# Shared network of a mixture-of-experts layer: the product of silu and up written twice by VectorE, and the rounding step taken off ScalarE

## The edit

ScalarE's step `hidden_high` (a copy that rounds the product to the high part) is gone with its semaphore. `hidden` on VectorE issues the multiplication twice: first into the high buffer, which rounds it, then in full over silu's result. It signals once, after the second. The wait for `h_used` (the down matmuls of chunk n - 2 have read the high buffer) moves from ScalarE's copy to a place ahead of VectorE's first multiplication. `hidden_low` now waits for VectorE's own `h_ready`.

```diff
-            def hidden_high(act, i, n, h_f, h_h):
-                p = fs[n]
-                act.wait_ge(h_ready, FCS * i + n + 1)
-                reached(act, h_used, FCS * i + n - 1)
-                nc.scalar.activation(h_h[0:p, n % 2, :], h_f[0:p, n % 2, :], ACT.Copy).then_inc(hh_ready, 1)
...
-            def hidden(dve, i, n, h_f):
+            def hidden(dve, i, n, h_f, h_h):
                 p = fs[n]
                 dve.wait_ge(*gates2.read(i, f"g{n}"))
-                reached(dve, hh_ready, FCS * i + n - 1)
-                nc.vector.tensor_tensor(h_f[0:p, n % 2, :], h_f[0:p, n % 2, :], psum[2 + n % 2][0:p, :], ALU.mult).then_inc(h_ready, 1)
+                reached(dve, h_used, FCS * i + n - 1)
+                up = psum[2 + n % 2]
+                nc.vector.tensor_tensor(h_h[0:p, n % 2, :], h_f[0:p, n % 2, :], up[0:p, :], ALU.mult)
+                nc.vector.tensor_tensor(h_f[0:p, n % 2, :], h_f[0:p, n % 2, :], up[0:p, :], ALU.mult).then_inc(h_ready, 1)
 
             def hidden_low(dve, i, n, h_f, h_h, h_l):
                 p = fs[n]
-                dve.wait_ge(hh_ready, FCS * i + n + 1)
+                dve.wait_ge(h_ready, FCS * i + n + 1)
                 nc.vector.tensor_tensor(h_l[0:p, n % 2, :], h_f[0:p, n % 2, :], h_h[0:p, n % 2, :].bitcast(f32),
                                         ALU.subtract).then_inc(hl_ready, 1)
```

More of the change, by code:

```diff
@@ L450, in sandwich_kernel @@
             pos_ready, member_ready = sem("pos_ready"), sem("member_ready")
-            h_ready, hh_ready, hl_ready = sem("h_ready"), sem("hh_ready"), sem("hl_ready")
+            h_ready, hl_ready = sem("h_ready"), sem("hl_ready")
             h_used, ys_stored = sem("h_used"), sem("ys_stored")
@@ L703, in first_chunk @@
                     rows_high(act, m + 1)
-                hidden_high(act, m, n, h_f, h_h)
                 if n == 4:
@@ L1197, in _ @@
                 keep_att(SEQS - 1, 1)
-                hidden_high(act, 0, 0, h_f, h_h)
                 for n in (1, 2, 3):
@@ L1481, in body @@
                         if at(i, SEQS) and u == 15:
-                            hidden(dve, 0, 0, h_f)
+                            hidden(dve, 0, 0, h_f, h_h)
                             for n in range(2 * C, SHARED):
@@ L1495, in _ @@
                 choose_second(dve, "b", 0)
-                hidden(dve, 0, 1, h_f)
+                hidden(dve, 0, 1, h_f, h_h)
                 hidden_low(dve, 0, 1, h_f, h_h, h_l)
@@ L1500, in _ @@
                 residual_add(SEQS - 1, (0, 1, 2, 3))
-                hidden(dve, 0, 2, h_f)
+                hidden(dve, 0, 2, h_f, h_h)
                 choose_first(dve, "a", 0)
@@ L1505, in _ @@
                 residual_scale()
-                hidden(dve, 0, 3, h_f)
+                hidden(dve, 0, 3, h_f, h_h)
                 choose_second(dve, "a", 0)
@@ L1961, in _ @@
                         if m > 0:
-                            hidden(dve, m, 0, h_f)
+                            hidden(dve, m, 0, h_f, h_h)
                             hidden_low(dve, m, 0, h_f, h_h, h_l)
@@ L1965, in _ @@
                             take_logits(dve, "a", m)
-                            hidden(dve, m, 1, h_f)
+                            hidden(dve, m, 1, h_f, h_h)
                             choose_first(dve, "a", m)
                             hidden_low(dve, m, 1, h_f, h_h, h_l)
-                            hidden(dve, m, 2, h_f)
+                            hidden(dve, m, 2, h_f, h_h)
                             choose_second(dve, "a", m)
                             hidden_low(dve, m, 2, h_f, h_h, h_l)
-                            hidden(dve, m, 3, h_f)
+                            hidden(dve, m, 3, h_f, h_h)
                             hidden_low(dve, m, 3, h_f, h_h, h_l)
                         place(dve, "a", m)
-                        hidden(dve, m, 4, h_f)
+                        hidden(dve, m, 4, h_f, h_h)
                         take_logits(dve, "b", m + 1)
@@ L1978, in _ @@
                         choose_first(dve, "b", m + 1)
-                        hidden(dve, m, 5, h_f)
+                        hidden(dve, m, 5, h_f, h_h)
                         rows_low(dve, m + 1)
@@ L2444, in _ @@
                         gate_silu(act, i, 0, s_f)
-                        hidden_high(act, i, 0, s_f, s_h)
                         gate_silu(act, i, 1, s_f)
@@ L2448, in _ @@
                             gate_silu(act, i, n, s_f)
-                            hidden_high(act, i, n - 1, s_f, s_h)
                             if q >= 1:
@@ L2452, in _ @@
                         gate_silu(act, i, 4, s_f)
-                        hidden_high(act, i, 3, s_f, s_h)
-                        hidden_high(act, i, 4, s_f, s_h)
                         gate_silu(act, i, 5, s_f)
                         rows_high(q + 1)
-                        hidden_high(act, i, 5, s_f, s_h)
                         if q == 0:
@@ L2530, in _ @@
                         i = HALF + q
-                        hidden(dve, i, 0, s_f)
+                        hidden(dve, i, 0, s_f, s_h)
                         hidden_low(dve, i, 0, s_f, s_h, s_l)
@@ L2534, in _ @@
                             norm(q - 1)
-                        hidden(dve, i, 1, s_f)
+                        hidden(dve, i, 1, s_f, s_h)
                         hidden_low(dve, i, 1, s_f, s_h, s_l)
@@ L2538, in _ @@
                             add_expert(q, 0, 0)
-                        hidden(dve, i, 2, s_f)
+                        hidden(dve, i, 2, s_f, s_h)
                         hidden_low(dve, i, 2, s_f, s_h, s_l)
@@ L2542, in _ @@
                             add_expert(q, 0, 1)
-                        hidden(dve, i, 3, s_f)
+                        hidden(dve, i, 3, s_f, s_h)
                         hidden_low(dve, i, 3, s_f, s_h, s_l)
@@ L2548, in _ @@
                         sum_stats(q, 0)
-                        hidden(dve, i, 4, s_f)
+                        hidden(dve, i, 4, s_f, s_h)
                         hidden_low(dve, i, 4, s_f, s_h, s_l)
-                        hidden(dve, i, 5, s_f)
+                        hidden(dve, i, 5, s_f, s_h)
                         rows_low(q + 1)
```

## What the kernel has to compute

```python
def _swiglu_mlp(x, wg, wu, wd):
    return jax.nn.silu(x @ wg) * (x @ wu) @ wd
...
y = jnp.einsum('te,etd->td', combine, expert_out).astype(x.dtype)   # routed experts
y = y.reshape(identity.shape)
return y + _swiglu_mlp(identity, sw_gate, sw_up, sw_down)           # sw_gate, sw_up: 256 x 704
...
x = x + _layernorm(_L0_ffn_ref(...))
```

## The kernel as it stood

| | us |
|---|---|
| median of three runs (1981.6 to 1985.16) | 1984.12 |
| the profiled execution's own time | 1986.74 |
| its span in the trace | 1984.9 |
| TensorE busy in the span | 1787.4 (90%) |
| VectorE busy in the span | 1288.0 (65%) |
| ScalarE busy in the span | 996.0 (50%) |
| stretch 1760 to 1960 (200 us): TensorE, VectorE, ScalarE busy | 182.76, 160.03, 87.26 |
| stretch 1100 to 1206 (106 us): TensorE, VectorE, ScalarE busy | 105.97, 70.54, 36.09 |

### Profiler output for the unedited kernel

How to read it: one execution, slowest core, us unless ns; L and a number is a source line. 1 busy time by engine, 2 the same in 40 slices (tenths; PEclk the granted TensorE clock), 3 DMA queues, 4 the chain that set the end, 5 groups by cost and what they waited for, 6 DMA issues and landing times.

```text
span 1984.9 us, 42072 instructions
## 1 busy us (share of the span) xinstructions
PE 1787.4 (90%) x13138; PEld 1451.5 (73%) x13139; DVE 1288.0 (65%) x3120; ACT 996.0 (50%) x2314; POOL 806.9 (41%) x970
## 2 busy tenths in 40 slices
PE   0799999999999999987989996999999999989995
PEld 0566666666666666655878885999999999977774
DVE  3467887788888888775556666533333333377885
ACT  0356776666766677665323333444444444334443
POOL 2045555555555555453286763000000000176673
PEclk9889998899999999887899997999999999999997
DMA  2655565556656665433444433222222222357663
GB/s 45 93 81 84 105 104 106 87 97 108 108 108 108 108 107 105 84 79 111 126 167 157 136 113 105 73 71 72 73 72 73 71 74 71 122 170 223 211 202 106
DMA packets 184271, 214.28 MB, mean 108 GB/s; under 512 B 28449, under 2 KB 150818, under 8 KB 184130
## 3 DMA queue, kind: packets, MB, share of 16 engines
q1 hardware_dynamic: 170690, 178.38, 39.4%
q0 software_dynamic: 12288, 33.57, 5.2%
q10 hardware_dynamic: 1152, 0.52, 0.2%
HBM read 92.66 MB, written 68.81 MB: 81 GB/s over the span
## 4 chain that ended last, share of the span: by engine, by line
PE 66%; DVE 9%; issue 7%; ACT 7%; POOL 5%; DMA 3%; SPq 2%; ACTq 1%; POOLq 0%; DVEq 0%
PE bank L2260 5%; PE bank L1517 5%; PE bank L2261 4%; PE bank L2262 4%; PE bank L488 4%; PE bank L1572 4%; PE bank L489 4%; PE bank L490 4%; PE bank L1537 4%; PE bank L1519 3%; PE bank L1518 3%; ACT prob L1013 3%; PE bank L2281 2%; PE bank L2283 2%; PE bank L2282 2%
## 5 line engine op out<-in xcount | busy, mean ns | idle before, releaser
L2407 POOL DMA_INDIRECT f_y<-yg_scratch,index_all x128 | 129.4, 1011 | 552.4 <-DMA yg_scratch<-b_y 514.7
L884 POOL TENSOR_SCALAR_AFFINE_SELECT prob<-prob 128x512 f32<-128x512 f32 x256 | 163.4, 638 | 397.5 <-ACT prob L1013 397.4
L1013 ACT ACTIVATE prob<-bank 128x512 f32<-128x512 f32 (+1 forms) x512 | 248.8, 539 | 115.3 <-PE bank L1559 112.8
L2151 DVE TENSOR_TENSOR b_h<-b_h,bank 128x352 f32<-128x352 f32 x136 | 70.8, 521 | 291.3 <-ACT b_h L2099 291.3
L1292 DVE COPY_PREDICATED bank<-from_prev,bank 128x512 f32<-128x512 int32 x192 | 133.0, 693 | 104.8 <-PE bank L1537 100.8
L1295 DVE TENSOR_REDUCE row_max<-bank 128x4 f32<-128x512 f32 x256 | 177.2, 692 | 31.2 <-PE bank L1537 24.1
L2260 PE MATMUL bank<-wgu_h,bxT_h 128*128 x544 | 180.5, 332 | 1.4 <-issue 0.7
L2261 PE MATMUL bank<-wgu_l,bxT_h 128*128 x544 | 177.0, 325 | 0.0
L2262 PE MATMUL bank<-wgu_h,bxT_l 128*128 x544 | 176.2, 324 | 0.0
L2099 ACT ACTIVATE b_h<-bank 128x352 f32<-128x352 f32 x136 | 63.0, 463 | 211.3 <-PE bank L2262 211.3
L1572 PE MATMUL bank<-prob,v_sb 128*32 128x256 f32 (+1 forms) x2048 | 164.0, 376 | 0.5 <-ACT pvT L1020 0.5
(11 more groups left out here) (327 smaller groups left out, 5238.0 us busy)
## 6 DMA issues: line engine op xcount, KB each, us to landing
bx<-xg_scratch SPq DMA_DIRECT2D x136, 128.0 KB, 2.0
yg_scratch<-b_y SPq DMA_DIRECT2D x136, 128.0 KB, 1.7
kS<-qk_h SPq DMA_DIRECT2D x128, 128.0 KB, 3.7
qS<-qk_h SPq DMA_DIRECT2D x128, 128.0 KB, 5.9
x_in<-in_L_attn_x_dram SPq DMA_DIRECT2D x16, 512.0 KB, 4.9
kS<-qk_l SPq DMA_DIRECT2D x64, 128.0 KB, 4.8
qS<-qk_l SPq DMA_DIRECT2D x64, 128.0 KB, 6.7
x_res<-in_L_attn_x_dram SPq DMA_DIRECT2D x16, 512.0 KB, 3.9
```

The lines of the kernel that those rows point to most:

```text
L884: op = e.affine_select(out=own, in_=own, compare_op=ALU.is_gt, fill=0.0, base=0, pattern=[[0, HG], [1, P]], channel_multiplier=-1)
L1013: e.activation(prob[:, u % SLOTS, 2 * hp:2 * hp + 2, 0:w], src[:, :, 0:w], ACT.Exp, scale=SCALE).then_inc(keyed.frees[hp], 1)
```

## Forecast, written ahead of the run

The prediction took VectorE to set the pace in the closing stage and TensorE to be busy nearly throughout the middle stage. It summed 1984 + 11 (closing stage) + 4 (middle stage and opening) = 1999 us, range 1990 to 2008.

## Timing with the edit

Slower: a run takes 3.2% more time than it did.

The changed kernel takes 2046.32 us (median of 9 runs, 2032.3 to 2052.05) against 1982.44 us of the kernel before (10 runs): 3.16% slower, ratio 1.0316 with a 95% interval of 1.029 to 1.0341. That is 64 us, where 15 were forecast.

The account below looks back on a forecast made before the run.

Parts of the forecast that it names:

- That chunk 5 of the closing stage would wait: Closing stage, chunk 5: low part 1.3 to 2.1 us later; 8 sequences at about 1.4 us give +11 us.
- That a product followed at once by its low part saves 0.06 us: Closing stage, chunks whose low part directly follows the product: nearly free, some 0.06 us saved, five times a sequence.
- The way in which the kernel could have become faster: Closing stage: VectorE's removed 40 us idling outweighs 33 us new work, wait seldom binds; 1979 us; chance of faster 0.05.
- That about 0.4 us a sequence would reach TensorE in the middle stage, +4 us with the opening: Middle stage, routing behind chunk 5's low part: slips some 1.2 us, about 0.4 reaching TensorE; +4 us with opening sequence.
- That ScalarE's 96 copies lay off the path in the middle stage: ScalarE's removed work, 96 copies of 0.63 us, was claimed to lie off the path.

## Looking back

### Why the prediction was wrong

The direction was right, the size was not: 15 us were forecast, 64 were measured, outside the range.

The main cause of the loss is the wait that moved from ScalarE to VectorE, in front of everything that VectorE does next: the rounded buffer can only be written when TensorE has finished the down matmuls of chunk n - 2. Added to the kernel before by itself, with one multiplication and ScalarE's rounding kept, it cost 28 us. Taken away from the changed kernel with a third buffer (in all sequences but the first), with both multiplications kept, it gave back 46 of the 64 us. The doubled work without the wait cost 18 us. The two together cost 18 us more than the sum of the two apart (64 against 28 + 18). The rows bear out why in part: the second multiplication then stands behind the wait, in front of work that TensorE is waiting for. TensorE's waits for the next rows' low part `rT_l` ahead of the logits' matmuls came to 5.1 us in the changed kernel, none with the wait alone and 0.7 us with the multiplications alone; its waits for the closing stage's low part came to 14.3, 10.8 and 3.5 us.

**That chunk 5 of the closing stage would wait: right, and near in size, but not the whole of that stage.** The prediction had VectorE wait for the down matmuls of chunk 3 and bring the low part 1.3 to 2.1 us late, 11 us in eight sequences. The trace shows VectorE's idling of 1.54 us there, and TensorE's wait for the low part rose from 0.46 to 1.80 us in the two sequences compared, one from each trace, and from 3.9 to 14.3 us in all, 1.3 us for each of the eight sequences where 1.4 were forecast. (The bounds 1.3 and 2.1 don't come out of the terms given for them: 0.6 to 1.7 us of waiting and 0.6 us of multiplication are 1.2 to 2.3.) With the next input's low part formed before the multiplications of chunk 5, inside that idling, the closing stage shortened from 253.2 to 240.3 us and the kernel took 2028.91 us. But the stage had lost 20.1 us. The term counted the later signal of the up bank only as a delay of chunk 5: TensorE's waits for that bank were eight, 16.0 us in all, before, and twenty, 22.5 us in all, after. And TensorE was busy 4 us longer, though its mean clock was 0.96 both times; that part isn't explained.

**That a product followed at once by its low part saves 0.06 us: right.** 1.32 us against 1.39 us in the rows of the two traces. The way in which the kernel could have become faster, 40 us of VectorE's idling in the closing stage for ScalarE's copy against the new multiplications, did not come about: that idling went, and the stage still became 20.1 us longer. (The 33 us of new work set against it are 48 multiplications at their shown 0.69 us; at the 0.6 us by which they start apart they are 29.)

**That about 0.4 us a sequence would reach TensorE in the middle stage, +4 us with the opening: this is the step that failed.** The stage lost 36.4 us. The prediction looked at chunk 5 alone, since it had been the chunk that mattered in the closing stage. There its reading held: the low part of chunk 5 came just in time, 1.0 us of waiting in all. Its 0.4 us for the routing behind that had no source, and 0.72 us were measured in the sequence read (TensorE's wait for `rT_l`, 5.1 us in seven waits). The larger wait comes in chunk 4, which the prediction did not look at. TensorE's order there is: logits, down matmuls of chunk 2, turn the next rows into the bank that held the logits. VectorE's is: product of chunk 4, then copy the logits out. With the wait, the product starts when the down matmuls end, and the logits' copy comes two multiplications later, while TensorE waits for it: 1.64 us in each of six sequences, 9.9 us in all. Copying the logits before the product of chunk 4 took all of this away, shortened the stage by 19.2 us and brought the kernel to 2023.68 us, with the same work and the same waits on VectorE. The waits for `rT_l` stayed at 5.1 us in that kernel: they belong to chunk 5, where `rT_l` stands behind the two multiplications. TensorE's longer wait for the routing's `member` (7.2 for 4.5 us) has no run of its own; that it comes from VectorE's lateness too is not shown.

**The clock: an omission.** The sum had no term for it. In the middle stage 17 us of the loss are idle time of TensorE, but 19 us are the same matmuls running longer, at a mean granted clock of 0.89 for 0.95. With the moved wait alone, 6.7 us of added idle time in that stage stood beside 16.3 us of longer busy time, at 0.91. After an idle time of 1.80 us in the closing stage, triples of matmuls came every 1.28 us instead of 0.70 us for some 3 us. Idle time is not all that goes with a lower clock: before the change TensorE had none in two sequences of the middle stage, and its clock was 0.95 in one and 1.00 in the other. With waits of 1.64 and 0.72 us in each sequence it was 0.91 in both sequences compared.

**That ScalarE's 96 copies lay off the path in the middle stage: not tested by itself, and it should have warned.** No run took the copies away alone; with the copies gone, both multiplications in place and the wait taken away, the kernel was still 18 us slower than before. Where ScalarE's copy waited 2.69 us for the down matmuls, TensorE did not wait behind it. The change took these 0.63 us copies off ScalarE, and their wait went with them to VectorE, where TensorE does wait behind it.

### What to carry to other kernels

When an operation moves to another engine, its waits move with it, and every instruction behind it in the new engine's order now waits too. Follow that order past the operation: for each thing in it that the awaited engine will need soon (here the logits' bank, in front of TensorE's next matmuls), there is a closed loop in which both engines idle in turn. Check every place where the wait can bind, not only the chunk that was critical before; then see whether a third buffer removes the wait, or whether what the other engine needs can go in front of it, and price each new idle time of TensorE at more than its length, since its clock can fall after it. No fixed factor comes out of these runs: 19 us of longer busy time stood beside 17 us of added idling in the middle stage and 4 beside 16 in the closing stage, but 16 beside 7 in the middle stage with the wait alone.

### What the runs showed of the hardware

Six waits of 1.64 us for the logits' copy, in a stage of some 300 us, were visible in TensorE's mean granted clock: 0.89 with them, 0.92 with the copy moved ahead (9.9 us less waiting for it, 7.6 us less busy time for the same matmuls), 0.95 before the change. Two multiplications that don't depend on each other started 0.60 us apart on VectorE although each is shown as 0.69 us, so 96 more of them are an estimated 58 us of its order (96 times 0.60). VectorE's busy time rose by 68.6 us; the other 10 us are not explained. By the Trainium skill, "Trainium Architecture — The Big Picture", section "Inside one NeuronCore", each engine runs its own stream of instructions and meets the others only through semaphores. The trace agrees, and shows what a wait does inside one stream: VectorE's copy of the logits, whose data had been ready since the logits' matmuls, started 1.2 us after the product that it didn't need (1166.92 to 1168.12).
